# Gathers two tiles ahead, stores in two transfers ahead of the refills, and idle products of TensorE in the first tile

### What is the reference?

```python
e = jnp.stack([tbl_f[ids[:, f]] for f in range(39)], axis=1)      # 512 x 39 x 16
x0 = xk = e
for idx, (W, b) in enumerate(params):                             # three layers of 128
    z = jnp.einsum('bhd,bkd,hks->bsd', x0, xk, W) + b[None, :, None]
    z = jax.nn.relu(z)
    if idx != n_layers - 1:
        xk = z[:, :64, :]; direct.append(z[:, 64:, :])
    else:
        direct.append(z)
z = jnp.sum(jnp.concatenate(direct, axis=1), axis=-1)             # 512 x 256
h = jnp.concatenate([z, dense_ctx], axis=1)
h = jnp.maximum(h @ W_top1 + b_top1, 0.0)
h = jnp.maximum(h @ W_top2 + b_top2, 0.0)
y = h @ W_top3
```

### Which lines change?

The gathers of tile t+2 are made in tile t, the first of them (CARRY) at the end of tile t-1. A store is two transfers, in which a source of stride 0 makes the five copies, in place of nine, and the last copy is whole; the store of tile t+2 stands ahead of the refill of tile t. TensorE multiplies idle products into acc[1], which nobody reads, 22 ahead of the first contraction and 12 behind it; the first ones wait until tile 0 is stored.

```diff
@@ -53,9 +53,8 @@
 GJ_FULL = 9
 FIELDS_FULL = GJ_FULL * P // TB
 REST_GP = (FIELDS - FIELDS_FULL) * TB
-LAST_GP = 96
-X0_ROWS = FIELDS * (COPIES - 1) + LAST_GP * GJ_FULL // TB
-assert FIELDS_FULL * TB == GJ_FULL * P and REST_GP <= P and LAST_GP * GJ_FULL % TB == 0
+X0_ROWS = FIELDS * COPIES
+assert FIELDS_FULL * TB == GJ_FULL * P and REST_GP <= P
 assert X0_ROWS >= P + max(QUAD_ROW) + STEP * (QUAD - 1)
 
 
@@ -88,11 +87,16 @@
 assert GROUPS[2][-1][0] == "s"
 assert CHUNKS0 <= EARLY_QUADS * QUAD
 
-GATHERS_AFTER = [(0, 1), (1, 2), (2, 3), (3, 4), (4, 9), (9, 9), (9, 9), (9, GJ), (GJ, GJ), (GJ, GJ)]
-
-FIRST_GATHERS = GJ - PL[1]
-FIRST_GATHERS_AFTER = [(0, 0)] * PL[1] + [(0, 8), (8, 8), (8, 9), (9, 9), (9, GJ), (GJ, GJ)]
+
+
+GATHERS_AFTER = [(1, 2), (2, 3), (3, 4), (4, 5), (5, GJ)] + [(GJ, GJ)] * (P_TILE - 5)
+CARRY = 1
+FIRST_GATHERS = 5
+FIRST_GATHERS_AFTER = [(5, 6), (6, 7), (7, 8), (8, 9), (9, GJ)] + [(GJ, GJ)] * (P_TILE - 5)
 assert len(GATHERS_AFTER) == len(FIRST_GATHERS_AFTER) == P_TILE
+
+FIRST_IDLE, SECOND_IDLE = 22, 12
+assert WIDE * WIDE * LAYER == N and S[0] >= WIDE
 H1, H2 = 512, 256
 EARLY = 2
 
@@ -220,7 +224,7 @@
 
         OTHER_INC = 16 * (len(SECTIONS) - 1)
         QUAD_INC = 16
-        STORED_INC = 16 * (2 * COPIES - 1)
+        STORED_INC = 32
 
         block = ctx.enter_context(nc.Block())
 
@@ -244,23 +248,23 @@
                 sp.wait_ge(rows_in[odd], at(sp, half, 16 * GJ, 16 * GJ))
                 a = x0_dram[t, 0]
                 m = GJ_FULL * DIM
-                for copy in range(COPIES):
-                    parts = P if copy < COPIES - 1 else LAST_GP
-                    sp.dma_start(bass.AP(tensor=a.tensor, offset=a.offset + copy * FIELDS * N, ap=[[m, parts], [1, m]]),
-                                 gathered[0:parts, odd, 0:m]).then_inc(x0_stored[odd], 16)
-                for copy in range(COPIES - 1):
-                    sp.dma_start(bass.AP(tensor=a.tensor, offset=a.offset + (copy * FIELDS + FIELDS_FULL) * N,
-                                         ap=[[DIM, REST_GP], [1, DIM]]),
-                                 gathered[0:REST_GP, odd, m:m + DIM]).then_inc(x0_stored[odd], 16)
+                for parts, columns, first in ((P, slice(0, m), 0), (REST_GP, slice(m, m + DIM), FIELDS_FULL * N)):
+                    n = columns.stop - columns.start
+                    sp.dma_start(bass.AP(tensor=a.tensor, offset=a.offset + first,
+                                         ap=[[n, parts], [FIELDS * N, COPIES], [1, n]]),
+                                 gathered[0:parts, odd, columns].rearrange("p (o n) -> p o n", o=1)
+                                 .to_broadcast([parts, COPIES, n])).then_inc(x0_stored[odd], 16)
+
+            def load_chunks(t, parity, c, k, loaded):
+
+                a = x0_dram[t, 0]
+                sp.dma_start(x0_pairs[:, parity, c:c + k, :],
+                             bass.AP(tensor=a.tensor, offset=a.offset + (QUAD_ROW[c // QUAD] + STEP * (c % QUAD)) * N,
+                                     ap=[[N, P], [STEP * N, k], [1, N]])
+                             ).then_inc(loaded, 16)
 
             def load_quad(t, parity, q):
-
-                c = QUAD * q
-                a = x0_dram[t, 0]
-                sp.dma_start(x0_pairs[:, parity, c:c + QUAD, :],
-                             bass.AP(tensor=a.tensor, offset=a.offset + QUAD_ROW[q] * N,
-                                     ap=[[N, P], [STEP * N, QUAD], [1, N]])
-                             ).then_inc(quad_in[parity][q], 16)
+                load_chunks(t, parity, QUAD * q, QUAD, quad_in[parity][q])
 
             store(0, 0, 0)
             sp.wait_ge(x0_stored[0], STORED_INC)
@@ -273,7 +277,6 @@
             load_other(1, 1)
             for q in range(QUADS):
                 load_quad(1, 1, q)
-            store(2, 0, 1)
 
             def refill(t, parity, half):
 
@@ -288,13 +291,14 @@
                 for q in range(EARLY_QUADS, QUADS):
                     load_quad(after_next, parity, q)
 
+            store(2, 0, 1)
             refill(0, 0, 0)
-            store(3, 1, 1)
             with sp.Fori(0, (TILES - 4) // 2) as turn:
                 for i in (1, 2):
                     t = sp.snap(turn * 2 + i)
+                    store(sp.snap(t + 2), i % 2, sp.snap(turn + (i // 2 + 1)))
                     refill(t, i % 2, sp.snap(turn + i // 2))
-                    store(sp.snap(t + 3), 1 - i % 2, sp.snap(turn + 2))
+            store(TILES - 1, (TILES - 1) % 2, (TILES - 1) // 2)
             refill(TILES - 3, (TILES - 3) % 2, (TILES - 3) // 2)
 
         @block.gpsimd
@@ -322,22 +326,22 @@
                 nc.gpsimd.tensor_tensor(plain[:, plain_buffer(g), 0:k, :], x0_pairs[:, parity, c:c + k, :],
                                         over_chunks(xk[:, parity, :], k), ALU.mult).then_inc(plain_ready, 1)
 
-            def gather_tile(t, rows=GJ):
-                number_rows(t, t % 2)
+            def gather_tile(t, odd, rows=GJ):
+                number_rows(t, odd)
                 pool.sem_clear(row_numbers)
                 for j in range(rows):
-                    gather(t % 2, j)
+                    gather(odd, j)
 
             pool.wait_ge(first_ids_loaded, 16)
-            gather_tile(0)
+            gather_tile(0, 0)
             pool.wait_ge(ids_loaded, 16)
-            gather_tile(1)
+            gather_tile(1, 1)
             pool.wait_ge(other_in[0], OTHER_INC)
             for i in range(PL[0]):
                 pool.wait_ge(quad_in[0][of_kind("p", 0)[i][0] // QUAD], QUAD_INC)
                 multiply(0, i, i - PL[0], 0)
             pool.wait_ge(x0_stored[0], STORED_INC)
-            gather_tile(2, FIRST_GATHERS)
+            gather_tile(2, 0, FIRST_GATHERS)
 
             def tile(t, parity, half):
 
@@ -346,9 +350,9 @@
                 quads = at(pool, half, QUAD_INC, QUAD_INC)
                 next_quads = at(pool, half, QUAD_INC, QUAD_INC * (1 + parity))
                 next_other = at(pool, half, OTHER_INC, OTHER_INC * (1 + parity))
-                ahead, odd = 3, 1 - parity
                 first = isinstance(t, int) and t == 0
-                gathers = not (isinstance(t, int) and t + ahead >= TILES)
+                gathers = not (isinstance(t, int) and t + 2 >= TILES)
+                carries = not (isinstance(t, int) and t + 3 >= TILES)
 
                 stored = at(pool, half, STORED_INC, STORED_INC * (1 + parity))
                 steps = [(1, i) for i in range(PL[1])]
@@ -368,14 +372,11 @@
                     if not (isinstance(p, int) and p + n < PLAIN_RING):
                         pool.wait_ge(plain_used, p + (n + 1 - PLAIN_RING))
                     multiply(layer, i, n, parity if layer else 1 - parity)
-                    if first and n < PL[1]:
-                        gather(0, FIRST_GATHERS + n)
                     for j in range(*(FIRST_GATHERS_AFTER if first else GATHERS_AFTER)[n]) if gathers else ():
-                        if not j:
-                            pool.wait_ge(x0_stored[odd], stored)
-                            number_rows(at(pool, t, 1, ahead), odd)
-                            pool.sem_clear(row_numbers)
-                        gather(odd, j)
+                        gather(parity, j)
+                if carries:
+                    pool.wait_ge(x0_stored[1 - parity], stored)
+                    gather_tile(at(pool, t, 1, 3), 1 - parity, CARRY)
 
             tile(0, 0, 0)
 
@@ -649,8 +650,18 @@
                 return last
 
 
+            def idle_products(count):
+
+
+                for _ in range(count):
+                    nc.tensor.matmul(acc[1][:, :], w_hi[0][:, 0, 0, :],
+                                     w_hi[0][:, 0:WIDE].rearrange("p i j s -> p (i j s)"), start=True, stop=True)
+
             pe.wait_ge(w_split, 3)
+            pe.wait_ge(x0_stored[0], STORED_INC)
+            idle_products(FIRST_IDLE)
             contract(0, 0, S[0], -S[0], PL[0], -PL[0], 0)
+            idle_products(SECOND_IDLE)
 
             def tile(t, parity, half):
                 s, p = at(pe, t, S_TILE, S[0]), at(pe, t, P_TILE, PL[0])
```

### What did one profiled run look like?

One profiled execution on the slowest core, in us unless ns is written; L12 is line 12 of the kernel. 1 busy time (PEld: TensorE's weight loads), 2 busy tenths in 40 slices (PEclk: granted clock), 3 DMA queues, 4 the chain that ended last, 5 costly groups with the idle time before them and its releaser, 6 DMA issues.

```text
span 640.4 us, 7593 instructions
## 1 busy us (share of the span) xinstructions
PE 597.6 (93%) x2004; PEld 377.0 (59%) x2004; DVE 552.5 (86%) x498; ACT 348.0 (54%) x433; POOL 518.6 (81%) x340
## 2 busy tenths in 40 slices
PE   0069899999999999999999999999999999999998
PEld 0046566666656666666666666666666666666553
DVE  1379979999999999999999999999999999999550
ACT  3254636565564747466555747465655647465322
POOL 5678999989898998989899998989898956748250
PEclk9989999999999999999999999999999999999999
DMA  9678181644628091735637190825537180902000
GB/s 224 183 265 320 23 316 48 244 131 153 219 72 299 16 337 21 271 101 176 197 108 263 35 337 3 298 74 203 170 141 230 62 307 0 327 17 71 1 0 0
DMA packets 74957, 100.25 MB, mean 157 GB/s; under 512 B 16033, under 2 KB 30369, under 8 KB 74946
## 3 DMA queue, kind: packets, MB, share of 16 engines
q1 hardware_dynamic: 65248, 94.18, 42.8%
q10 hardware_dynamic: 4578, 4.66, 2.7%
q0 software_dynamic: 5120, 1.29, 1.7%
HBM read 94.10 MB, written 6.00 MB: 156 GB/s over the span
## 4 chain that ended last, share of the span: by engine, by line
PE 87%; POOL 8%; issue 2%; DMA 2%; SPq 1%; ACT 0%; POOLq 0%
PE acc L623 38%; PE acc L632 30%; PE acc L637 15%; POOL gathered L313 5%; POOL plain L322 3%; PE split L692 1%; DMA gathered<-tables,rows_now 1%; DMA x_scratch<-gathered 1%; PE split L647 1%; DMA ids_sb<-ids 0%; PE acc L647 0%; SPq L249 0%; PE xk_ps L647 0%; PE split L643 0%; PE xk_ps L697 0%
## 5 line engine op out<-in xcount | busy, mean ns | idle before, releaser
L322 POOL TENSOR_TENSOR plain<-x_pairs,xk_sb 128x1024 f32<-128x1024 f32 x144 | 341.0, 2393 | 44.2 <-ACT xk_sb L428 43.2
L423 ACT CAST prod_hi<-split 128x1024 fp32r<-128x1024 f32 x224 | 223.7, 1014 | 200.8 <-DVE split L536 197.6
L536 DVE TENSOR_TENSOR split<-x_pairs,xk_ps 128x1024 f32<-128x1024 f32 x224 | 273.3, 1227 | 34.6 <-DMA x_pairs<-x_scratch 8.0
L623 PE MATMUL acc<-plain,w_plain 128*128 128x512 f32 x608 | 286.3, 595 | 3.0 <-POOL plain L322 3.0
L545 DVE TENSOR_TENSOR prod_lo<-split,prod_hi 128x1024 fp32r<-128x1024 f32 x224 | 272.3, 1219 | 14.0 <-ACT prod_hi L423 14.0
L632 PE MATMUL acc<-prod_hi,w_lo 128*128 128x512 f32 x448 | 236.4, 528 | 37.6 <-ACT prod_hi L423 37.6
L313 POOL DMA_INDIRECT gathered<-tables,rows_now x160 | 154.0, 962 | 47.1 <-issue 32.7
L632 PE MATMUL acc<-prod_hi,w_hi 128*128 128x512 f32 x448 | 177.1, 395 | 0.0
L623 PEld LDWEIGHTS acc<-plain,w_plain 128*128 128x128 f32 x608 | 115.1, 190 | 93.0 <-issue 76.2
L637 PE MATMUL acc<-prod_lo,w_hi 128*128 128x512 f32 x448 | 140.5, 395 | 0.0
L632 PEld LDWEIGHTS acc<-prod_hi,w_lo 128*128 128x128 f32 x448 | 85.3, 190 | 85.8 <-issue 72.0
(11 more groups left out here) (31 smaller groups left out, 49.0 us busy)
## 6 DMA issues: line engine op xcount, KB each, us to landing
x_pairs<-x_scratch SPq DMA_DIRECT2D x80, 1024.0 KB, 7.2
x_scratch<-gathered SPq DMA_DIRECT2D x64, 72.0 KB
gathered<-tables,rows_now POOLq DMA_INDIRECT x160
x_other<-x_scratch SPq DMA_DIRECT2D x32, 80.0 KB
x_other<-x_scratch SPq DMA_DIRECT2D x16, 96.0 KB
x_scratch<-gathered SPq DMA_DIRECT2D x64, 6.0 KB
wt_sb<-wt ACTq DMA_DIRECT2D x2, 512.0 KB, 4.5
x_scratch<-gathered SPq DMA_DIRECT2D x16, 54.0 KB
```

Of the source, the lines that this page charges most:

```text
L322: nc.gpsimd.tensor_tensor(plain[:, plain_buffer(g), 0:k, :], x0_pairs[:, parity, c:c + k, :], over_chunks(xk[:, parity, :], k), ALU.mult). ...
L423: nc.scalar.copy(prod_hi[:, buf, 0:k, :], split[:, psum_buffer(g), 0:k, :]).then_inc(hi_ready, 1)
L536: nc.vector.tensor_tensor(split[:, psum_buffer(g), 0:k, :], x0_pairs[:, parity, c:c + k, :], over_chunks(xk_ps[parity][:, :], k), ALU.mult ...
L623: last = nc.tensor.matmul(out, w_plain[layer][:, g, j, :], plain[:, slot, j, :], start=start, stop=False)
```

### How fast was the old version?

| | |
|---|---|
| median of three runs | 643.3 us (643.11 to 643.7) |
| the profiled execution: its own time, its span | 642.25 us, 640.4 us |
| TensorE busy | 597.6 us (93%), 2004 matmul records |
| VectorE busy | 552.5 us (86%) |
| GpSimd busy | 518.6 us (81%), of it multiplies 341.0, gathers 154.0 |
| ScalarE busy | 348.0 us (54%) |
| chain of waits | PE 87%, POOL 8%, issue 2%, DMA 2% |

### Faster or slower?

| | before | after |
|---|---|---|
| median | 643.5 us (643.11 to 644.35, 4 runs) | 637.54 us (636.55 to 638.65, 4 runs) |
| profiled execution: time, span | 642.25, 640.4 us | 637.85, 636.0 us |
| TensorE busy, matmul records | 597.6 us, 2004 | 604.4 us, 2038 |
| GpSimd busy, gathers | 518.6 us, 154.0 | 520.2 us, 155.1 |

The ratio is 0.99, 95% interval 0.9886 to 0.9915: 6.0 us faster. The 34 more matmul records are the idle products.

What follows compares the result with a forecast made beforehand. TensorE was taken as the bound, never waiting from about 80 us to the last tile, so only earlier losses count: 1.8 + 2.5 + 3.0 = 7.3 us, 643.3 - 7.3 = 636.0 us, range 633.4 to 639.8.

Steps and rivals of the forecast that it cites:

- the start: SyncE's tile 0 stores ahead of the first load: two issues, about 1 us each, replace nine taking 4.1 us; 1.8 us gained.
- the clock: TensorE's granted clock, 0.82 from 45 to 60 us and low in the first contraction: idle products keep it up, 2.5 us gained.
- GpSimd's wait: Layer 2 of tile 0: without eight gathers in a row ahead, TensorE's 3.0 us wait for GpSimd's plain products goes.
- No loss in the middle: After tile 0: ten gathers per tile still fit, and stores ahead of refills have half a tile to land; no loss.
- The feared hold of 0.8 us a tile: Carried gather ahead of each tile's first multiply holds TensorE in 13 tiles: 10.4 us lost, near 646.4 us; slower: 0.04.

### Why was the prediction right on the time and wrong on one term?

The prediction was 636.0 us, 643.3 less 1.8 for the start, 2.5 for the clock and 3.0 for GpSimd's wait; measured were 637.54 us against 643.5, 6.0 us less, inside the range of 633.4 to 639.8. One term was right by the traces, one too small, one wrong. That the total came within 1.5 us is in part luck: the 2.5 us for the clock were not there, and the other two terms brought more than forecast.

**The main cause is the order of GpSimd's work in tile 0.** The kernel before puts eight gathers in a row ahead of GpSimd's first multiply of layer 2, and TensorE waits 2.6 and 0.4 us for it. GpSimd began that multiply at 69.39 us; in the changed kernel it is free at 58.2 us, begins at 64.73, when its operand is there, and TensorE does not wait for it. With the new order of gathers alone (stores ahead of refills belong to it; the two were not tried apart) the kernel took 639.2 us against 643.83, ratio 0.9937 (0.9916 to 0.9958), and TensorE's wait was gone. The traces put 3.3 us on it: from TensorE's first product of layer 2 in tile 0 to its first dense product it is 534.57 us before and 531.25 after. With the old order kept and all the rest changed, the kernel took 641.75 us against 643.98, and the wait, now 3.2 us, was back. The term of 3.0 us fits the traces. By whole executions the order alone is worth 4.6 us, with 2.7 to 5.4 as the interval; its trace has 3.6 us of that behind the first product of layer 2.

**The start was worth somewhat more than forecast.** The prediction took 1.8 us for two store issues in place of nine: 2.1 us of issue time, less something for a longer landing. With nine put back the changed kernel took 640.04 us in place of 637.54, 2.5 us more; between the two kernels without idle products it is 639.2 - 636.25 = 3.0 us. The traces show 1.8 to 2.1 us less from the first store issue to the first load issue, but by larger parts than forecast: the issues take 0.95 us in place of 4.1, 3.2 us less, and SyncE then waits 2.4 us in place of 1.0 until the stores have landed. Another 0.1 to 0.5 us lie in tile 0's first contraction (11.10 to 11.17 us to VectorE's first product of layer 1 in the four kernels with two transfers a store, 11.26 to 11.63 with nine). The rest of the difference lies in when the first quad lands, which scatters: VectorE starts between 5.0 and 7.4 us after that quad's issue in the eight traces. A single pair of traces showed only 0.5 us of gain at TensorE's first real product (33.1 and 32.6 us), and would have misled.

**The step that failed is the clock, 2.5 us.** The prediction counted 44 products at 0.341 us against 0.292 and called the difference lost, with one microsecond perhaps kept by VectorE. Nearly all of it was kept, and no comparison of whole executions shows a gain. The clock did rise: granted 1.00 from 45 to 60 us where it was 0.82. But in tile 0 VectorE runs from its first product of layer 1 to those of layer 2 with a single pause, of 0.7 us, so a faster TensorE mostly comes early and waits: 0.45 us for VectorE and 1.31 us for ScalarE, where it had not waited. With the new gathers, layers 1 and 0 take 22.69 us with the idle products and 22.89 without; with nine-transfer stores it is 22.67 and 23.21. Some 6 us at half the clock cost 0.2 and 0.5 us there, not 2.5. Without any idle product the changed kernel took 636.25 us, ratio 0.9884 (0.9867 to 0.99), no worse than 637.54; whether the 1.3 us between them are real is open, as the intervals overlap. With nine-transfer stores it was 639.2 us without idle products and 640.04 with them, which points the same way. In the traces of these four kernels the time from VectorE's first product of layer 1 to the end is 0.1 and 0.4 us shorter with idle products, so a loss would have to lie ahead of it; no run shows what would cause it. Put alone into the kernel before, the idle products made it slower, 644.41 against 643.83 us, ratio 1.0016 (1.0003 to 1.003). Its one trace shows a loss of that kind: TensorE waits 1.3 us for ScalarE and soon 2.9 us for GpSimd, the granted clock falls, and four plain records take 3.78 us in place of 1.98. In the trace of the kernel before, the wait of 2.59 us, with none shortly ahead of it, left the clock full; whether its being shorter or its being alone decides was not tried.

The Trainium skill, "TensorE: Matmul & The Clock Gate", Part 1, has it that "the default state is throttled, and activity releases the throttle". The traces agree: idle products raise the clock before the first real one, and it was low again after TensorE had stood still for 3.4 us between the 22nd idle product and that one. The page also says that the cold count varies from run to run in one kernel; here the mean granted clock of the changed kernel was 0.997 in three executions and 1.000 in the fourth.

**No loss in the middle, as forecast.** The feared hold of 0.8 us a tile by the carried gather did not come: GpSimd waits on ScalarE 17.2 us between 95 and 590 us where it waited 28.6, so its work still fits, and TensorE makes 342 products between 200 and 300 us in both.

So the sum reads, by what was measured: about 3.3 us for GpSimd's wait by the traces (4.6 by whole executions), 2.5 to 3.0 us for the stores, and for the idle products nothing, or up to about 1.3 us against them. Order and stores together, without idle products, made the kernel before 7.7 us faster (643.98 to 636.25); the whole change made it 6.0 us faster.

### What carries over to other kernels?

A low clock on the engine that bounds the kernel is lost time only where its supplier is ahead of it. Before pricing it, look whether the supplier has idle time in that stretch: VectorE was busy 14.35 of 15 us there, and some 6 us at half the clock cost 0.2 to 0.5 us. Look for bursts on a feeding engine that stand just ahead of work that another engine waits for, above all in the first tile, where no queue is filled yet; and keep the transfers at the head of the program few, since each issue there moves everything behind it.

### What did the runs show of the hardware?

- An issue of 640 pieces of 576 bytes takes SyncE about as long as one of 128: the two issues of a store, of 640 and 480 pieces, took 0.95 us together, five of up to 128 pieces 2.26 us, all nine 4.1 us. The prediction had 2 us for the two. The Trainium skill, "DMA: Bandwidth & Descriptors", in the section "Anatomy of one DMA", says of transfers that GpSimd issues that many descriptors can be emitted before the incremental cost shows; these transfers, issued by SyncE, behave alike.
- A store source of stride 0 made all five copies, and the transfer took 2.7 us from issue to landing (median of 16).
- VectorE, which waits for the first quad, starts 5.0 to 7.4 us after that quad's issue in eight traces. The DMA engines are full meanwhile: their share is 0.99 to 1.07 from 26 to 32 us in the kernel before. That is of the size of the whole spread of a kernel's executions, 636.55 to 638.65 us.
- Waits of TensorE of 1.3 us and then 2.9 or 3.2 us, with about 2 us of work between, were followed by a low clock in both kernels that had them; a wait of 2.59 us by itself was not. Ahead of the first contraction, waits behind idle products at full clock went both ways: after 1.3 us the clock stayed full, after 3.0 and 3.4 us it was low at once, and after 3.2 us it was full for some four products and then low. Whether the wait shortly before or the longer wait itself decides is not shown.
